# The feed-forward chain inside the attention stage of a fused vision-transformer layer

## The edit

The tokens are computed three chunks ahead instead of two, in one block behind the up projection. The output projection goes between the second and third and the third and fourth transposed scores; the sum with the residual, the norm of the feed-forward and its turn follow inside the attention stage: the turn stands between the sixth and the seventh weighing. GpSimd's power for that norm comes after its third mask. The last sum goes into xn[1] instead of h1, and banks are dealt anew.

```diff
-TURN_AT, TOKENS_AT = 11, 22
+TURN_AT, POWER_AT = 11, 2
-    out_banks, v_banks = [dense[1], far[1]], [score[1], near]
-    turn_banks = [[near, value_bank], [value_bank, score[0]]]
+    out_banks, v_banks = dense, [score[0], near]
+    turn_banks = [[near, value_bank], dense]
-    up_banks = [far[0], far[1], dense[0], dense[1]]
+    up_banks = [far[0], far[1], score[1], value_bank]
...
 # TensorE, body
-            n, m, b = c + 1, c + 2, c - 1
+            n, m, b = c + 1, c + 3, c - 1
...
-            if tok:
-                tokens(m, 0)
-                tokens(m, 1)
             if attend:
                 for i in range(G):
                     if i >= E_SLOTS:
                         weigh(c, i - E_SLOTS, front)
                     scores_t(c, i)
-                    if tok and i == 2:
-                        tokens(m, 2)
                     scores_t_near(c, i, front)
-                    if ffn and i == G - 1:
-                        project_out(b, 0, attend, front)
-                        project_out(b, 1, attend, front)
+                    if ffn and i in (1, 2):
+                        project_out(b, i - 1)
                 for i in range(G - E_SLOTS, G):
                     weigh(c, i, front)
+                    if ffn and i == G - E_SLOTS:
+                        turn_ffn(b)
...
-            if tok:
-                for piece in range(3, 6):
-                    tokens(m, piece)
             if front:
                 project_v(n, 0, 0)
-            if ffn:
-                turn_ffn(b, attend)
-            if front:
                 project_v(n, 0, 1)
-            if tok:
-                turn_tokens(m)
             if ffn:
                 for k in range(KH):
-                    ffn_up(b, k, tok)
+                    ffn_up(b, k, attend)
+            if tok:
+                for piece in range(6):
+                    tokens(m, piece)
             if front:
                 project_v(n, 1, 0)
                 project_v(n, 1, 1)
+            if tok:
+                turn_tokens(m)
 # TensorE, ahead of the first body
+        for piece in range(6):
+            tokens(2, piece)
+        turn_tokens(2)
...
 # project_v, image 0
-                    pe.wait_ge(exp_far.sem, exp_far.all(n - 1))
+                    pe.wait_ge(o_ready.sem, o_ready.all(n - 1))
...
 # ScalarE, body, after the exponentials
                 keep_sums(c, QUADS - 2)
+                if ffn:
+                    split_turned(1, b)
                 keep_sums(c, QUADS - 1)
...
-            if ffn:
-                gelus(b)
+            if ffn:
+                gelus(b, range(G_SLOTS))
+            if norm:
+                normalise_front(c + 2)
+            if ffn:
+                gelus(b, range(G_SLOTS, KH))
...
 # VectorE, body, after times_tables
-            if front:
-                rotate(n, 0)
-                split_qk(n, 0)
-                middle_part(n, 0)
-                last_part(n, 0)
-                rotate(n, 1)
-                split_qk(n, 1)
             if ffn:
                 residual(b)
                 stats_of(1, h1, range(TILES))
                 moments_of(1, b)
             if front:
-                middle_part(n, 1)
+                rotate(n, 0)
+                split_qk(n, 0)
             if ffn:
                 normalise(b)
             if front:
+                middle_part(n, 0)
+                last_part(n, 0)
+            if ffn:
+                split_turned(1, b)
+            if norm:
+                dve.wait_ge(h_ready.sem, h_ready.all(c + 2))
+                stats_of(0, h_new, range(TILES))
+                moments_of(0, c + 2)
+            if front:
+                rotate(n, 1)
+                split_qk(n, 1)
+            if norm:
+                shift_front(c + 2)
+            if front:
+                middle_part(n, 1)
                 last_part(n, 1)
             if ffn:
-                split_turned(1, b)
...
-                for pair in range(2, KH, 2):
+                for pair in range(0, KH, 2):
                     split_g(b, pair)
 # GpSimd, body
             if attend:
                 for i in range(G):
                     mask(c, i)
-            if ffn:
-                power(1, b)
-            if tok:
-                power(0, m)
+                    if ffn and i == POWER_AT:
+                        power(1, c - 1)
+            elif ffn:
+                power(1, c - 1)
+            if norm:
+                power(0, c + 2)
```

More of the change, by code:

```diff
@@ L482, in store, with body @@
             sp.wait_ge(out_ready.sem, value)
-            sp.dma_start(dst.rearrange("t p d -> p t d"), h1[:, :, :]).then_inc(out_stored.sem, 16)
-        def body(c, attend=True, front=True, tok=True, prefetch=True, ffn=True, late=True):
+            sp.dma_start(dst.rearrange("t p d -> p t d"), xn[1][:, :, :]).then_inc(out_stored.sem, 16)
+        def body(c, attend=True, front=True, norm=True, tok=True, prefetch=True, ffn=True, late=True):
             if ffn:
+                load_h(c - 1)
                 spread_shares(c - 1)
@@ L503, in _ @@
         load_x(1, 0)
+        store_h(0)
         load_x(2, 1)
         load_stack(0, -1)
-        store_h(0)
+        store_h(1)
+        load_x(3, 2)
         body(0, ffn=False, late=False)
@@ L509, in _ @@
         body(2)
-        with sp.Fori(3, CHUNKS - 3) as c:
+        with sp.Fori(3, CHUNKS - 4) as c:
             body(c)
[L512 to L516, removed]
+        body(CHUNKS - 4, prefetch=False)
+        body(CHUNKS - 3, prefetch=False, tok=False)
+        body(CHUNKS - 2, prefetch=False, tok=False, norm=False)
+        body(CHUNKS - 1, prefetch=False, tok=False, norm=False, front=False)
+        body(CHUNKS, prefetch=False, tok=False, norm=False, front=False, attend=False)
+        body(CHUNKS + 1, prefetch=False, tok=False, norm=False, front=False, attend=False, ffn=False)
         sp.wait_ge(out_stored.sem, out_stored.all(CHUNKS - 1))
@@ L529, in tokens @@
                 if there(n - 4):
-                    pe.wait_ge(out_ready.sem, out_ready.count(n - 4, 1))
+                    pe.wait_ge(xn_lo_done[1].sem, xn_lo_done[1].all(n - 4))
                 elif there(n - 1):
[L532 to L538, removed]
+                    pe.wait_ge(h_ready.sem, h_ready.all(n - 1))
             steps = [(k, a, b) for k in range(KF) for a, b in ((x_hi, w["tok_hi"]), (x_lo, w["tok_hi"]), (x_hi, w["tok_lo"]))]
@@ L555, in turn_tokens, with turn_ffn @@
                     mm.then_inc(tok_done.sem, 1)
-        def turn_ffn(b, attend):
+        def turn_ffn(b):
             pe.wait_ge(xn_done[1].sem, xn_done[1].all(b))
-            if attend:
-                pe.wait_ge(o_ready.sem, o_ready.all(b + 1))
             for k in range(KD):
+                pe.wait_ge(h1_ready.sem, h1_ready.count(b, k + 1))
                 for t in range(TILES):
@@ L570, in turn_front @@
             pe.wait_ge(xn_done[0].sem, xn_done[0].all(n))
+            if there(n - 1):
+                pe.wait_ge(v_ready.sem, v_ready.all(n - 1))
+            if there(n - 3):
+                pe.wait_ge(gelu_done.sem, gelu_done.all(n - 3))
             for k in range(KD):
@@ L618, in scores @@
                     pe.wait_ge(exp_far.sem, exp_far.all(c - 1))
-            if f == 1:
                 pe.wait_ge(v_ready.sem, v_ready.count(c, 2))
-            if f == 2 and there(c - 2):
-                pe.wait_ge(gelu_done.sem, gelu_done.count(c - 2, 6))
+            if f == 1 and there(c - 2):
+                pe.wait_ge(gelu_done.sem, gelu_done.count(c - 2, 7))
             if f >= 4:
@@ L711, in weigh, with project_out @@
             mm.then_inc(pv_done.sem, 1)
[L713 to L718, removed]
+        def project_out(b, u):
+            if there(b - 1):
+                pe.wait_ge(out_ready.sem, out_ready.count(b - 1, u + 1))
+            else:
+                pe.wait_ge(h_ready.sem, h_ready.count(b + 3, u + 1))
             if u == 0:
@@ L727, in project_out, with ffn_up @@
             mm.then_inc(proj_done.sem, 1)
[L729 to L734, removed]
+        def ffn_up(b, m, attend):
             if m == 0:
@@ L738, in ffn_up @@
                 pe.wait_ge(xn_lo_done[1].sem, xn_lo_done[1].all(b))
-                pe.wait_ge(h1_ready.sem, h1_ready.all(b))
+                if attend:
+                    pe.wait_ge(exp_far.sem, exp_far.all(b + 1))
+            if m == 3 and attend:
+                pe.wait_ge(o_ready.sem, o_ready.count(b + 1, 3))
+            if m >= 4:
+                pe.wait_ge(gelu_done.sem, gelu_done.count(b, m - 3))
             steps = [(k, v) for k in range(KD) for v in (xn_hi[1], xn_lo[1])]
@@ L745, in ffn_up, with ffn_down @@
             mm.then_inc(up_done.sem, 1)
-        def ffn_down(b, unit):
+        def ffn_down(b, unit, norm):
             k, m = divmod(unit, KH)
-            if m == 0:
-                pe.wait_ge(gelu_done.sem, gelu_done.count(b, KH - 1 + k))
+            if m == 0 and norm:
```

(100 more changed lines are left out.)

25 lines of the change are left out of this document (11 added, 14 removed).

## The program it belongs to

```python
h = einsum('bnf,fh->bnh', patches(x), W)              # 768 -> 256
n = layernorm(h)
q, k, v = low-rank projections of n, 16 heads of 16   # rotary on half of q and k
att = softmax(causal(q @ k.T / 4))
h = h + (att @ v) @ Wc
n = layernorm(h)
g = gelu(n @ binarize(w1).T + b1)                     # 256 -> 1024
out = h + g @ binarize(w2).T + b2                     # 1024 -> 256
```

## Baseline

| what | value |
|---|---|
| time, median of 3 | 1790.8 us (1787.74 to 1791.18) |
| profiled execution: time, span | 1796.01 us, 1794.3 us |
| busy PE / DVE / ACT / POOL | 91% / 82% / 57% / 33% |
| mean granted clock of TensorE | 0.973 |
| POOL power for a reciprocal root (rstd<-shifted) | x64, 1172 ns each |
| PE idle before the scores' mask product L634 into score | 28.3 us, of it 19.6 on the load of k_stack |

### Profiler output for the unedited kernel

The page is one execution under the profiler, slowest core; times in us unless marked ns, Lnnn a source line. Parts: engine busy times, 40 slices in busy tenths (PEclk is TensorE's granted clock), DMA queues, the critical chain, the costliest instruction groups (busy, mean ns, idle before and its releaser), DMA issues.

```text
span 1794.3 us, 48133 instructions
## 1 busy us (share of the span) xinstructions
PE 1625.1 (91%) x15648; PEld 1471.3 (82%) x15648; DVE 1473.4 (82%) x3174; ACT 1016.9 (57%) x2109; POOL 599.6 (33%) x647
## 2 busy tenths in 40 slices
PE   6667999999999999999999999999999999999874
PEld 6656888888888888888888888888888888888764
DVE  4556888889988888899888888998888889988843
ACT  0243666556656665566566655665666556656441
POOL 1132343334323433343234333432343334322220
PEclk9878999999999999999999999999999999999887
DMA  5234345444444454444444545444345444443411
GB/s 204 95 100 133 106 145 152 146 144 126 125 139 112 139 149 145 143 129 123 140 111 138 150 146 148 126 121 141 103 144 150 146 143 126 126 118 104 118 34 36
DMA packets 130894, 229.79 MB, mean 128 GB/s; under 512 B 34878, under 2 KB 113312, under 8 KB 119840
## 3 DMA queue, kind: packets, MB, share of 16 engines
q1 hardware_dynamic: 130848, 229.18, 43.1%
HBM read 149.22 MB, written 65.03 MB: 119 GB/s over the span
## 4 chain that ended last, share of the span: by engine, by line
PE 49%; issue 15%; DVE 13%; DMA 9%; ACT 5%; POOL 3%; SPq 2%; DVEq 1%; ACTq 0%; POOLq 0%
PE dense L542 11%; PE dense L756 6%; DMA g<-shares 5%; PE value_bank L706 3%; DVE g_hi L1193 3%; DVE g_lo L1196 3%; PE score L638 2%; PE dense L725 2%; PE score L605 2%; PE far L725 2%; PE far L638 2%; PE score L634 2%; SPq L419 2%; PE far L670 2%; DMA shares<-sums 2%
## 5 line engine op out<-in xcount | busy, mean ns | idle before, releaser
L1315 POOL TENSOR_SCALAR_AFFINE_SELECT e_far<-e_far 128x512 f32<-128x512 f32 x256 | 169.0, 660 | 524.1 <-ACT e_far L936 524.0
L936 ACT ACTIVATE e_far<-far 128x392 f32<-128x392 f32 x352 | 166.3, 501 | 123.1 <-PE far L670 123.0
L1307 POOL TENSOR_TENSOR x_lo<-x_raw,x_hi 128x1176 fp32r<-128x1176 f32 x62 | 165.8, 2695 | 203.1 <-ACT x_hi L871 203.1
L1112 DVE TENSOR_REDUCE negmax<-score 98x2 f32<-98x392 f32 (+1 forms) x384 | 199.0, 551 | 18.6 <-PE score L638 18.6
L1300 POOL TENSOR_TENSOR rstd<-shifted,minus_half 98x4 f32<-98x4 f32 x64 | 75.0, 1172 | 416.6 <-DVE shifted L1064 416.6
L1112 DVE TENSOR_REDUCE negmax<-far 98x2 f32<-98x392 f32 (+1 forms) x384 | 203.2, 556 | 5.7 <-PE far L638 0.4
L1321 POOL TENSOR_SCALAR_AFFINE_SELECT e_near<-e_near 68x272 f32<-68x272 f32 x256 | 201.1, 785 | 0.0
L756 PE MATMUL dense<-g_hi,sign 128*128 128x392 f32 x512 | 195.0, 381 | 0.2
L542 PE MATMUL dense<-x_hi,tok_hi 128*128 128x392 f32 x384 | 141.0, 367 | 42.6 <-DVE h L1202 32.8
L756 PE MATMUL dense<-g_lo,sign 128*128 128x392 f32 x512 | 173.6, 339 | 0.0
L946 ACT ACTIVATE xn<-dense,b,alpha 128x392 f32<-128x392 f32 x64 | 43.4, 678 | 186.4 <-PE dense L756 186.4
(11 more groups left out here) (173 smaller groups left out, 4962.7 us busy)
## 6 DMA issues: line engine op xcount, KB each, us to landing
x_raw<-x_in SPq DMA_DIRECT2D x32, 1176.0 KB, 6.0
parts_kept<-part SPq DMA_DIRECT2D x192, 196.0 KB, 2.9
q_stack<-parts_kept SPq DMA_DIRECT2D x192, 196.0 KB, 3.6
k_stack<-parts_kept SPq DMA_DIRECT2D x192, 196.0 KB, 3.4
h_kept<-h_new SPq DMA_DIRECT2D x32, 392.0 KB
g<-o_sums SPq DMA_DIRECT2D x256, 49.0 KB, 2.2
g<-shares SPq DMA_DIRECT2D x128, 98.0 KB
h_now<-h_kept SPq DMA_DIRECT2D x32, 392.0 KB
```

The costliest lines, as they stand in the source:

```text
L936: act.activation(e_far[:, i % E_SLOTS, 2 * pair:2 * pair + 2, :].rearrange("k h q -> k (h q)"), far_banks[(2 * i + pair) % 3][:, 0:2 * T], ...
L1112: dve.tensor_reduce(negmax[:, heads, 2 * image + qt], max_banks[f % 4][0:Q, 0:count * keys].rearrange("q (h k) -> q h k", h=count), AX.X, ...
L1307: pool.tensor_tensor(x_lo[:, at, :], x_raw[:, at, :], seen(x_hi[:, at, :]), ALU.subtract).then_inc(x_lo_done.sem, 1)
L1315: pool.affine_select(out=tile, in_=tile, compare_op=ALU.is_ge, fill=0.0, base=0, pattern=[[0, 4], [1, P]], channel_multiplier=-1).then_inc ...
```

## A guess before measuring

It took TensorE as nearly always at work, VectorE close behind. Per steady chunk minus 1.2, minus up to 0.5, plus about 2.2: plus 0.5, times 28, or 14 us; prologue minus 6: about 1799 us, range 1750 to 1845.

## Measured

Run time went up by 5.4%.

The changed kernel takes 1888.9 us (median of 4, 1884.17 to 1892.64), against 1791.0 us before: ratio 1.054, 95% interval 1.051 to 1.058. It is 98 us slower; the forecast was 1799 us with a range of 1750 to 1845.

The account below looks back on a forecast made before the run.

Parts of the forecast that it names:

- The wait of the token products for their bank goes, minus 1.2 us a chunk: Steady chunk, TensorE: token products no longer wait for the addition that frees their bank; minus 1.2 us a chunk.
- GpSimd stalls for the variances, and the eighth mask ends about 16 us after the first transposed score: Attention stage: GpSimd's power waits for variances; fourth mask starts near 898.8 instead of 896.9, eighth ends near 906.
- TensorE idles 2 to 3 us for that, so the chunk grows by 0.5 us in all: Attention stage: without tokens as filler TensorE idles at the masks; about plus 2.2 us, steady chunk plus 0.5 in sum.
- VectorE is free sooner for the row maxima, minus up to 0.5 us: Steady chunk: VectorE, without idle time before the first row maximum, gets to the maxima sooner; minus up to 0.5 us.
- The prologue, minus 6 us: Kernel start: the third chunk's tokens can fill the wait for the first stacks; minus 6 us, once.

## Review

### Why the prediction was wrong

**The main cause.** The next chunk begins when its first score fill can start, and that waits for the later of two paths. The change made both 7.7 us longer, counted from the chunk's first transposed score: the fill moved from 27.8 to 35.5 us and the last load of the k stack from 26.8 to 34.5. The rest of the chunk gave 4.0 us back, so the chunk grew by 3.7 us, 51.1 to 54.8, and the kernel by 98 us, 1791.0 to 1888.9.

- *TensorE's own order.* The feed-forward norm's chain now stands in the attention stage. The masks from the fourth on come late, because GpSimd waits for the variances and then computes the power (2.3 us), and the normalised rows come late too, with the last two weighings standing behind their turn. TensorE stands still for both and then runs at half the clock, for some 3 to 7 us a chunk. The up projection begins at 21.0 us; with both waits gone it began at 17.8.
- *The stacks.* VectorE splits q and k into parts, which are stored and loaded again as the stacks for the scores. Its last split of q ends at 16.9 us instead of 7.1, since the residual, the statistics and the norm now stand ahead of it or inside it, and the fill can follow only some 17.5 to 18.5 us later, when the stores, k's own split and the twelve loads are done.

In the traced chunks TensorE's order set the fill in 7 of 11 and the stacks in 4, within about 1 us of each other, so taking away one delay alone bought little. With the power's wait alone taken away (which leaves the norm without its reciprocal root) the kernel took 1880.8 us, 8 us less and within the spread of its own runs (1872.1 to 1887.7); with only the turn put behind the last weighing 1900.1 us; with both 1823.3 us, 66 us less than the changed kernel. Halving the loads of the stacks too (half their rows then stay those of the first chunk) gave 1798.1 us, within 0.4% of the kernel before; half loads in the kernel before moved it only from 1793.7 to 1788.6 us.

**The sum that the time was forecast by, term by term.**

- *The wait of the token products for their bank goes, minus 1.2 us a chunk.* Right: it is not in the list of waits any more.
- *GpSimd stalls for the variances, and the eighth mask ends about 16 us after the first transposed score.* Right in mechanism and size: it ended at 16.0 us, against 12.4 before (905.4 in the chunk that the forecast read, which put it near 905.8). The fourth tile's mask began at 9.7 us, and at 7.4 with the power's wait taken away: 2.3 us of delay against a forecast of 1.9.
- *TensorE idles 2 to 3 us for that, so the chunk grows by 0.5 us in all.* This step failed. It took the masks as the only thing that the weighings wait for and TensorE's order as the only path to the next chunk, and it counted idle time but no lost speed. The chunk grew by 3.7 us. Of the 7.7 us by which the first fill moved back, the tokens moved in are only 2.15 us (12 products at 0.179 us). Of the 97 us between the profiled spans, 43 are idle time of TensorE and 54 the same products taking longer.
- *What the forecast didn't ask: when the rows are ready for the turn, and when the stacks are ready for the fill.* The norm ended 15.3 us after the first transposed score. The subtraction in the split of q in front of it took 2.83 us and the norm 3.20 us beside the masks; without a mask beside them the same forms take 1.0 and 1.38 us. The Trainium skill bears on this: the page GPSIMD Engine Reference, section Specifications, says that GpSimd's SBUF interface is shared with VectorE, with contention when a VectorE instruction runs in a two-port mode or has two SBUF inputs. The trace agrees for the split, which has two SBUF inputs; the norm reads one tensor, and no run here shows in which mode it ran. Which side pays differed from run to run: with the power's wait gone the split took 1.00 us and the mask beside it 1.22 instead of 0.63 us. The forecast carried durations of a stretch without masks into one with them, and asked nothing about the loads behind the split.
- *Nor was the clock in the sum.* In one traced chunk TensorE stood 1.65 us, then ran a few small products, and from about 943 to 950 us the granted clock was 0.50, its level of 1.2 GHz; eight weighing products took 0.88 instead of 0.54 us. The Trainium skill, page TensorE: Matmul & The Clock Gate, section What's actually happening, calls the throttled state the default, released by activity; the trace agrees in direction, since 15 added products a chunk brought the clock of the steady part to 1.00. That kernel took 1890.4 us, because the stacks held the fill: full clock alone wins nothing. But the clock is not free where the stacks come sooner. Without the power's wait the same program took 52.9 us a chunk where the mean clock was 0.97 or more (ten chunks) and 54.6 us where it was about 0.94 (eighteen), some 30 us in all.
- *VectorE is free sooner for the row maxima, minus up to 0.5 us.* It is free 5.8 us a chunk, but the fill comes late, so nothing starts sooner by it.
- *The prologue, minus 6 us.* Right in sign, too small: the first norm of the feed-forward began at 178.2 us instead of 192.3, of which 4.5 us are its earlier place in the body. The 31 intervals between first and last such norm grew by 110 us, the head shrank by 14, and that gives the 97 us by which the profiled spans differ. The end was not in the sum: the last two chunks took 113.0 us together, 98.5 before.

**What stays open.** With the power's wait gone, how much of the step from 1880.8 to 1823.3 us is the turn's place and how much the clock that recovered with it was not separated; added products in that kernel were not tried. The ten chunks at a clock of 0.97 or more took 52.9 us on average, against 52.2 for the steady chunks with the turn moved too, which points to the clock for the larger part. The stretch of masks and VectorE's instructions depends on how they fall together: with half loads and the turn last the masks took 11.0 us in sum instead of 10.0, and ate the gain. Why they fell so was not tried. Nor was another order on VectorE, with q's split ahead of the norm. Why full loads cost more in the last two chunks than in the steady ones was not looked into.

### What to carry to other kernels

When a chain over several engines is moved into a stage, write down for the instruction that opens the next stage every input that it needs, and how late each comes. Where two paths end within a microsecond of each other, removing a delay from one shows almost nothing, and only runs that remove several together show the price. Take the durations from a stretch with the same neighbours: here the same instruction took two to three times as long beside another engine's work as alone. And look at what else reads the engine whose order changed: here the stacks for the next scores hung on a split that ended ten microseconds later against the start of the stage.

### What the hardware showed beyond expectation

The same norm on VectorE took 1.38 us with GpSimd idle and 3.19 or 3.20 us beside masks. The subtraction in the split of q took 0.98 us with no mask beside it, and 1.00, 1.60 or 2.83 us beside masks. The masks were stretched in their turn: the smaller one (68x272) took 0.42 to 1.16 us, the larger one (128x512) 0.63 to 1.37 us.

Waits of TensorE of 1.65 and 1.11 us close together went with a granted clock of 0.50, while one wait of 0.9 to 2.6 us in every steady chunk of the kernel before left it at 1.00.
